# A layer of a graph network: eight blocks' products four steps sooner, four blocks normed beforehand instead of twelve, node loads behind the first gathers

## What was changed

- A new `run_product` replaces `run` for the product side (`relative`, `select`, `edge_high`, `edge_low`, `normalise`, transposes, both products, the adds, the stores): for blocks 0 to 7 each of these stages runs four steps sooner than its lag says; in the four steps after, these stages have nothing; from block 8 on they run where they did.
- ACT norms four blocks instead of twelve ahead of the pipeline; blocks 4 to 11 are normed in its steps. The node statistics of all twelve blocks stay ahead of the pipeline on DVE, in another order.
- SP loads four node blocks and one group of edge attributes at once; the next node blocks wait until the gathers of groups 0 and 1 have landed.
- POOL norms group 1 after two of the four gathers of group 2, and makes two constants later. DVE works out the scales of edge group 0 before the last steps of the window starts.
- The split of b2 into three parts moves from ahead of the pipeline into DVE's step 4, its spreading into ACT's step 7.

```diff
--- before.py
+++ after.py
@@ -59,13 +59,16 @@
 ZERO_DMAS = NODES // 125 * D // ZERO
 G_STEPS = 10
 G_DENSE = 4
-assert X_EARLY >= EARLY and UB % Z_SLOTS == UB % EA_SLOTS == AHEAD % Z_SLOTS == UP % V_SLOTS == 0
+assert X_EARLY == EARLY == 12 and UB % Z_SLOTS == UB % EA_SLOTS == AHEAD % Z_SLOTS == UP % V_SLOTS == 0
 
 B2_TAIL = 12
 B2_LAG = 9
 B2_POOL_LAG = 8
 
 
+FORWARD = 8
+EARLIER = 4
+NORMED = 4
 GATHER_LEAD = 3
 Z_LAG = 5
 SUM_LAG = 7
@@ -290,6 +293,15 @@
             if not isinstance(i, int) or 0 <= i * U + c < N_BLOCKS:
                 stage(i, c)
 
+        def run_product(stage, i, c, lag):
+
+            i, c = i + (c - lag) // U, (c - lag) % U
+            if isinstance(i, int) and -EARLIER <= i * U + c < FORWARD:
+                if i * U + c < FORWARD - EARLIER:
+                    stage(0, i * U + c + EARLIER)
+            elif not isinstance(i, int) or 0 <= i * U + c < N_BLOCKS:
+                stage(i, c)
+
         def is_last(i, c):
             return isinstance(i, int) and i * U + c == LAST
 
@@ -387,10 +399,15 @@
             with nc.allow_non_contiguous_dma(reason="124 elements once"):
                 nc.sync.dma_start(dst_i[1:EP, 0:1], dst_rows[0:EP - 1, EC - 1:EC]).then_inc(s_dst, 16)
 
-            for c in range(0, X_EARLY, 2):
-                load_x(sp, 0, c)
-                if c < 2 * AHEAD:
-                    load_attr(c // 2, c // 2)
+            load_x(sp, 0, 0)
+            load_attr(0, 0)
+            load_x(sp, 0, 2)
+            for g in range(2):
+                for half in range(2):
+                    sp.wait_ge(xs_gathered[g][half], 32)
+                load_attr(g + 1, g + 1)
+                load_x(sp, 0, 4 + 4 * g)
+                load_x(sp, 0, 6 + 4 * g)
 
             start_regs = [sp.alloc_register(f"window_start{w}") for w in range(WINS)]
 
@@ -500,8 +517,6 @@
             nc.gpsimd.memset(b2_ones[:], 1.0).then_inc(s_pool, 1)
             for w in range(WINS):
                 iota(base[:, :, w], [[2 * BLOCK, UP]], first=TILES * CUTS[w])
-            iota(offs[:], [[1, TILES], [TILES, WP]])
-            iota(g_col_t[:], [[1, 128]]).then_inc(s_pool, 1)
 
             def gather(slot, use, j):
 
@@ -574,20 +589,26 @@
             def step(i, c):
                 run_edges(gather_ahead, i, c, -GATHER_LEAD)
                 if (c - RELATIVE_LAG) % 2 == 1:
-                    run(relative, i, c, RELATIVE_LAG)
+                    run_product(relative, i, c, RELATIVE_LAG)
                 run_edges(normalise_edges, i, c, Z_LAG)
                 if (c - B2_POOL_LAG) % BATCH == 0 and not (isinstance(i, int) and i * U + c - B2_POOL_LAG >= N_BLOCKS - B2_TAIL):
-                    run(add_b2, i, c, B2_POOL_LAG)
+                    run_product(add_b2, i, c, B2_POOL_LAG)
 
             pool.wait_ge(s_ind, 16)
-            for g in range(AHEAD):
+            for g in range(2):
                 for j in range(TILES):
                     gather(g, 0, j)
-                if g > 0:
-                    normalise_early(g - 1)
+            normalise_early(0)
+            gather(2, 0, 0)
+            gather(2, 0, 1)
+            normalise_early(1)
+            gather(2, 0, 2)
+            gather(2, 0, 3)
+            iota(offs[:], [[1, TILES], [TILES, WP]])
+            iota(g_col_t[:], [[1, 128]]).then_inc(s_pool, 1)
             for c in range(GATHER_LEAD):
                 gather_ahead(0, c)
-            normalise_early(AHEAD - 1)
+            normalise_early(2)
 
             def in_any_order():
                 with pool.Fori(0, G_ROUNDS) as t:
@@ -711,6 +732,7 @@
             ve.tensor_tensor(gap[:, 0, 0:STARTS - 1], row[:, 1:STARTS], row[:, 0:STARTS - 1], ALU.subtract)
             dve.wait_ge(s_pool, 6)
             ve.tensor_tensor(gap[:, 1, 0:STARTS - 1], row[:, 0:STARTS - 1], reach[:, 0:STARTS - 1], ALU.subtract)
+            early_edge_scales(0)
             link(ve.scalar_tensor_tensor(out=low[:, 1:2], in0=ps_b[0:1, 0:1], scalar=0.5, in1=low[:, 2:3],
                                          op0=ALU.is_gt, op1=ALU.add))
             link(ve.tensor_reduce(low[:, 0:1], gap[:, :, 0:STARTS - 1], AX.XY, ALU.max))
@@ -718,36 +740,37 @@
             ve.scalar_tensor_tensor(out=flag[:], in0=low[:, 0:1], scalar=WIN_EDGES + 0.5, in1=low[:, 1:2],
                                     op0=ALU.is_gt, op1=ALU.add).then_inc(s_flag, 1)
 
-            def early_nodes(k):
-                for c in range(k * BATCH, (k + 1) * BATCH):
+            def early_nodes(blocks):
+                for c in blocks:
                     last = node_stats(0, c)
-                last.then_inc(s_early, 1)
-
-            early_edge_scales(0)
-            early_nodes(0)
+                    if c % BATCH == BATCH - 1:
+                        last.then_inc(s_early, 1)
+
+            def split_b2():
+                dve.wait_ge(s_prm, 64)
+                link(ve.tensor_copy(b2_part[:, 0, :], b2_sb[:, 0, :]))
+                link(ve.tensor_tensor(b2_sb[:, 1, :], b2_sb[:, 0, :], b2_part[:, 0, :], ALU.subtract))
+                link(ve.tensor_copy(b2_part[:, 1, :], b2_sb[:, 1, :]))
+                link(ve.tensor_tensor(b2_sb[:, 2, :], b2_sb[:, 1, :], b2_part[:, 1, :], ALU.subtract))
+                dve.wait_ge(s_pool, 6)
+                link(ve.tensor_scalar(b2_mix[:], b2_part[:, 0, :], b2_mask[:, 0:1], None, ALU.mult))
+                link(ve.scalar_tensor_tensor(out=b2_mix[:], in0=b2_part[:, 1, :], scalar=b2_mask[:, 1:2], in1=b2_mix[:],
+                                             op0=ALU.mult, op1=ALU.add))
+                ve.scalar_tensor_tensor(out=b2_mix[:], in0=b2_sb[:, 2, :], scalar=b2_mask[:, 2:3], in1=b2_mix[:],
+                                        op0=ALU.mult, op1=ALU.add).then_inc(s_b2, 1)
+
+            early_nodes((0, 1, 2, 3))
+            early_edge_stats(1)
             early_sum(0)
-            early_edge_stats(1)
+            early_edge_scales(1)
             early_scales(0)
-            early_edge_scales(1)
-            early_nodes(1)
+            early_nodes((4, 5))
             early_sum(1)
+            early_nodes((6, 7, 8, 9))
+            early_edge_stats(2)
+            early_edge_scales(2)
+            early_nodes((10, 11))
             early_scales(1)
-
-            dve.wait_ge(s_prm, 64)
-            link(ve.tensor_copy(b2_part[:, 0, :], b2_sb[:, 0, :]))
-            link(ve.tensor_tensor(b2_sb[:, 1, :], b2_sb[:, 0, :], b2_part[:, 0, :], ALU.subtract))
-            link(ve.tensor_copy(b2_part[:, 1, :], b2_sb[:, 1, :]))
-            link(ve.tensor_tensor(b2_sb[:, 2, :], b2_sb[:, 1, :], b2_part[:, 1, :], ALU.subtract))
-            dve.wait_ge(s_pool, 6)
-            link(ve.tensor_scalar(b2_mix[:], b2_part[:, 0, :], b2_mask[:, 0:1], None, ALU.mult))
-            link(ve.scalar_tensor_tensor(out=b2_mix[:], in0=b2_part[:, 1, :], scalar=b2_mask[:, 1:2], in1=b2_mix[:],
-                                         op0=ALU.mult, op1=ALU.add))
-            ve.scalar_tensor_tensor(out=b2_mix[:], in0=b2_sb[:, 2, :], scalar=b2_mask[:, 2:3], in1=b2_mix[:],
-                                    op0=ALU.mult, op1=ALU.add).then_inc(s_b2, 1)
-
-            early_edge_stats(2)
-            early_nodes(2)
-            early_edge_scales(2)
             early_scales(2)
             early_sum(2)
 
@@ -826,18 +849,20 @@
                                  x_t[:, c, :, :].rearrange("p j f -> p (j f)"), ALU.add).then_inc(o_ready, 1)
 
             def step(i, c):
+                if isinstance(i, int) and i * U + c == 4:
+                    split_b2()
                 run(rows_stats, i, c)
-                run(add, i, c, ADD_LAG)
+                run_product(add, i, c, ADD_LAG)
                 batch_ended = c % BATCH == 0
                 if batch_ended:
                     run(reciprocals, i, c, 1)
-                run(add_b2, i, c, B2_LAG)
+                run_product(add_b2, i, c, B2_LAG)
                 if (c - SELECT_LAG) % 2 == 1:
-                    run(select, i, c, SELECT_LAG)
+                    run_product(select, i, c, SELECT_LAG)
                 if batch_ended:
                     run(node_factor, i, c, 1)
                 if (c - LOW_LAG) % 2 == 1:
-                    run(edge_low, i, c, LOW_LAG)
+                    run_product(edge_low, i, c, LOW_LAG)
                 if batch_ended:
                     run(offsets, i, c, 1)
                 if (c - SUM_LAG) % BATCH == 0:
...
@@ -1002,38 +1030,40 @@
             early_edge_std(0)
             early_nodes(0)
             early_edge_std(1)
-            normalise(0, 0)
-            normalise(0, 1)
+            for c in range(3):
+                normalise(0, c)
             early_nodes(1)
-            for c in range(2, 6):
-                normalise(0, c)
             early_edge_std(2)
+            normalise(0, 3)
             early_nodes(2)
-            for c in range(6, EARLY):
-                normalise(0, c)
-            act.wait_ge(s_prm, 64)
-            act.wait_ge(s_b2, 1)
```

(40 more changed lines are left out.)

## The computation

```python
def _layernorm(x, axis=-1, eps=1e-05):
    m = jnp.mean(x, axis=axis, keepdims=True)
    v = jnp.var(x, axis=axis, keepdims=True)
    return (x - m) / jnp.sqrt(v + eps)
...
    h = jnp.maximum(_layernorm(x, axis=-1), 0.0)
...
    msg = jax.nn.relu(h[src] + edge_attr)
    agg = jax.ops.segment_sum(msg, dst, num_segments=x.shape[0])
    g = (1.0 + eps) * h + agg
    g = jax.nn.relu(g @ W1 + b1)
    return x + g @ W2 + b2
```

## Where the time went without the edit

| quantity | value |
|---|---|
| time, median of 3 runs | 625.41 us (624.95 to 625.82) |
| the profiled execution's own time | 624.51 us |
| its span | 622.8 us |
| PE busy | 569.7 us (91%) |
| ACT busy | 569.2 us (91%) |
| DVE busy | 534.8 us (86%) |
| POOL busy | 393.4 us (63%) |
| ACT, norm of h_t (`normalise`), 784 instructions on 196 blocks | 321.6 us |
| POOL, one indirect gather, mean | 1014 ns |
| gathered rows, median from issue to landing | 3.5 us |
| DMA engines, mean over the span | 260 GB/s |

### One profiled run, no edit

How to read it: one execution, slowest core, us unless ns; L and a number is a source line. 1 busy time by engine, 2 the same in 40 slices (tenths; PEclk the granted TensorE clock), 3 DMA queues, 4 the chain that set the end, 5 groups by cost and what they waited for, 6 DMA issues and landing times.

```text
span 622.8 us, 15742 instructions
## 1 busy us (share of the span) xinstructions
PE 569.7 (91%) x3631; PEld 456.1 (73%) x3631; DVE 534.8 (86%) x1377; ACT 569.2 (91%) x1332; POOL 393.4 (63%) x617
## 2 busy tenths in 40 slices
PE   1008999999999999999999999999999999999997
PEld 0006787788787787887887887877887878878886
DVE  4847999899999899899899899898898898998874
ACT  1575599999999999999999999999999999999993
POOL 7669867757666766766686776766766677632100
PEclk9999999999999999999999999999999999999999
DMA  8467789988989989988888989989889889886424
GB/s 258 141 190 225 234 278 284 298 273 280 292 285 292 301 264 289 295 271 295 282 259 296 301 265 291 292 269 294 285 266 306 284 270 306 262 250 207 128 102 158
DMA packets 123885, 162.22 MB, mean 260 GB/s; under 512 B 19987, under 2 KB 58128, under 8 KB 123852
## 3 DMA queue, kind: packets, MB, share of 16 engines
q10 hardware_dynamic: 53122, 99.67, 48.3%
q1 hardware_dynamic: 64458, 49.32, 26.1%
q0 software_dynamic: 6272, 12.86, 6.9%
HBM read 97.39 MB, written 64.40 MB: 260 GB/s over the span
## 4 chain that ended last, share of the span: by engine, by line
PE 64%; DVE 13%; issue 6%; ACT 6%; POOL 4%; ACTq 3%; DMA 2%; DVEq 0%; SPq 0%; POOLq 0%
PE ps_u L1101 22%; PE ps_o L1111 21%; PE ps_h L1094 10%; PE ps_h L1086 8%; DVE sel L805 4%; DVE stats L634 3%; PE ps_o L1107 2%; ACT hT L976 2%; DVE m_lo L795 2%; ACT m_hi L971 2%; POOL xs_t L508 2%; ACTq L943 1%; ACTq L366 1%; POOL z_t L525 1%; ACT h_t L963 1%
## 5 line engine op out<-in xcount | busy, mean ns | idle before, releaser
L963 ACT ACTIVATE h_t<-x_t,nbias,rstd 128x128 f32<-128x128 f32 x784 | 321.6, 490 | 3.0 <-DVE nbias L784 2.4
L1111 PEld LDWEIGHTS ps_o<-w_sb,uT 128*128 128x128 f32 x1568 | 205.4, 191 | 81.8 <-issue 71.3
L508 POOL DMA_INDIRECT xs_t<-in_x,ind_t x196 | 198.8, 1014 | 41.6 <-issue 37.4
L1101 PE MATMUL ps_u<-hT,w_sb 128*128 128x512 f32 x392 | 207.2, 610 | 5.9 <-ACT hT L976 4.0
L1111 PE MATMUL ps_o<-w_sb,uT 128*128 128x128 f32 x1568 | 206.3, 275 | 0.0
L825 DVE TENSOR_TENSOR o_t<-ps_o,x_t 128x512 f32<-128x512 f32 x196 | 133.5, 681 | 60.9 <-PE ps_o L1111 58.0
L1086 PE MATMUL ps_h<-ident,h_t 128*128 128x128 f32 x784 | 118.6, 274 | 34.6 <-issue 34.6
L634 DVE BATCH_NORM_STATS2 stats<-x_t 128x6 f32<-128x256 f32 x392 | 146.8, 416 | 0.0
L981 ACT ACTIVATE uT<-ps_u,b_sb 128x512 f32<-128x512 f32 x196 | 133.0, 679 | 2.9 <-PE ps_u L1101 2.9
L1094 PE MATMUL ps_h<-sel,m_hi 128*128 128x344 f32 (+1 forms) x392 | 125.4, 334 | 0.3 <-DVE m_lo L795 0.3
L976 ACT ACTIVATE hT<-ps_h 128x512 f32<-128x512 f32 x196 | 115.6, 590 | 5.0 <-PE ps_h L1094 4.7
(11 more groups left out here) (83 smaller groups left out, 252.0 us busy)
## 6 DMA issues: line engine op xcount, KB each, us to landing
out<-o_t ACTq DMA_DIRECT2D x97, 512.0 KB
x_t<-in_x ACTq DMA_DIRECT2D x91, 512.0 KB, 5.5
v_t<-msgs SPq DMA_DIRECT2D x294, 66.0 KB
msgs<-z_t SPq DMA_DIRECT2D x48, 264.0 KB
ea_t<-in_edge_attr SPq DMA_DIRECT2D x48, 256.0 KB, 5.4
xs_t<-in_x,ind_t POOLq DMA_INDIRECT x196, 3.5
x_t<-in_x SPq DMA_DIRECT2D x6, 512.0 KB, 10.1
ind_t<-in_indices SPq DMA_DIRECT2D x43, 4.0 KB, 5.2
```

The source lines that it names most:

```text
L508: pool.indirect_dma_start(out=xs_t[:, slot, j, :], out_offset=None, in_=x, in_offset=bass.IndirectOffsetOnAxis(ap=ind_t[:, slot, 0, j:j + ...
L963: last = sc.activation(h_t[:, c % H_SLOTS, j, :], x_t[:, c, j, :], ACT.Relu, bias=nbias[:, k, o + j:o + j + 1], scale=rstd[:, k, o + j:o + ...
L1101: te.matmul(ps_u[c % 2][:], w1_sb[:], hT[:, c % 4, :], start=True, stop=True).then_inc(psu_ready, 1)
L1111: last = te.matmul(ps[:, 128 * j:128 * j + 128], uT[:, c % 4, 128 * j:128 * j + 128], w2_sb[:], start=(j == 0 and not b2_by_pe(i, c)), sto ...
```

## Timing with the edit

New time over old: 0.9928, so faster.

The changed kernel takes 620.51 us (620.21 to 621.79, median of 4 runs) where the kernel before took 625.18 us beside it: ratio 0.9928, 95% interval 0.9911 to 0.9946, so 4.7 us faster. Measured a second time it took 619.74 us (median of 8 runs), ratio 0.9916 (0.9895 to 0.9937).

A forecast was written before the change was run, and what follows sets the result against it. It took ScalarE to bound the kernel from about 80 us, TensorE level with it. 9 us from the sooner start, less 2 and 3, plus 2 to 3 from gathers, gave 6.5 us: 619 us, range 613.5 to 624.5.

The forecast's parts named there:

- The time, 619 us within 613.5 to 624.5: Whole kernel: predicted 619 us, range 613.5 to 624.5; faster by over 0.2% with a chance of 0.82.
- the sum: Whole kernel: 9 us won, less 2 and 3 us, about 4; with 2 to 3 us from gathers, 6.5 us.
- ScalarE bounds the kernel, and its idle time in the ramp is what can be won: ScalarE bounds from about 80 us, TensorE level with it; ScalarE's 16.6 us idle from 45 to 81 us can be won.
- 9 us from the sooner start of TensorE: Ramp: without eight norms in front, TensorE starts near 36 us instead of 45.09, winning 9 us.
- 3 us lost in the gap: Four steps without product: TensorE waits for blocks 8 to 11 to be normed, costing 3 us.
- 2 us off because GpSimd limits: Ramp: GpSimd, busy 10.96 and 10.94 us of 12, takes 2 us off the gain; block 8 needs its gathers and windows.
- 2 to 3 us from sooner gathers: Prologue: fewer queued loads let the first group's last gather land some 2 us sooner, adding 2 to 3 us of gain.
- The way to the other side: Ramp: block 8 no sooner, a third of 13 us of norms falls where ScalarE is full; near 629 us; slower: 0.09.

## Looking back

### Why the prediction was right in its time and wrong in its main reason

The main cause of the gain is that the edge groups come through sooner, and it needs two parts of the change at once. One is the new prologue (node loads behind the first gathers, another order on VectorE and GpSimd, the split of b2 later), which lets GpSimd begin its pipeline at about 30 us instead of 36.5. The other is norming four blocks instead of twelve ahead of the pipeline, so that ScalarE's program sooner reaches the standard deviations that the norm of edge group 3 needs (the group with the messages of blocks 8 to 11): with both parts they are computed at 34 us instead of 44. With both, but without the shift (the product side of blocks 0 to 7 four steps sooner), the kernel took 618.1 us (0.9875 of the kernel before), less than the changed kernel with its 620.5 us. The four norms alone took 625.35 us (1.0010). The prologue alone took 623.5 us (0.9974): GpSimd then began at 30.4 us and waited 5.4 us for those deviations, which stood behind twelve norms. With the prologue put back, shift and four norms took 624.96 us (0.9998). All these are runs. That the norm of edge group 3 is the link is read from their traces: among the kernels without the shift the time goes with its start (38.03 us in the fastest, 43.23 to 44.84 us in the others). No run moved that norm alone.

- *The time, 619 us within 613.5 to 624.5.* Measured 620.51, and 619.74 a second time. That the sum came so near is in part luck: it counted too much for TensorE's sooner start and too little for GpSimd, and the two errors nearly cancel.
- *ScalarE bounds the kernel, and its idle time in the ramp is what can be won.* Right as a bound and in rough size: up to 81 us it was busy 42.2 us before and 46.7 us after, a difference of 4.5 us beside a measured gain of 4.7 us; after that ScalarE and TensorE run nearly full in both kernels. But the count does not explain the whole: without the shift it was 45.8 us, only 3.6 us more than before, beside a gain of 7.4 us.
- *9 us from the sooner start of TensorE, as the term that carries the sum.* This step failed. The start was sooner than said (first messages added at 33.85 us instead of 46.50, 12.6 us), and 4.7 us were gained. With the shift taken out they were added at 39.48 us and the kernel took 618.1 us, not more. With the old prologue put back they were added at 40.05 us, still 6.5 us sooner than before, and nothing was gained (624.96 us). With twelve norms kept, taking the shift out of the new prologue gave 623.50 us instead of 625.90, again no loss. So TensorE's start alone does not set the time; in the changed kernel it is followed by waits, 2.1 us for the messages of the third pair of blocks (pair 2) and 3.5 us behind block 7.
- *3 us lost in the gap, the four steps in which the product side has nothing.* Right in size, short in kind: TensorE idles 3.5 us for ScalarE's copy of block 8, then runs at half clock (granted clock 0.50) to 75 us. Filling its idle time with six products whose results are not used gave 618.65 us with the clock at 1.00, so the low clock accounts for some 1 to 2 us; the intervals touch, so this size is not settled.
- *2 us off because GpSimd limits.* Right in direction, far too small: with the old prologue, where GpSimd begins at 36.9 us, the whole gain is gone. It was booked as a correction of the sum and is the bound of the ramp: in the kernel before, the chain of waits that ended last goes through GpSimd's gathers and norms from 47 to 58 us. It had a second part that the sum did not see: the shift puts the wait of pair 2 for its windows ahead of the norm of group 3 in GpSimd's program, so that this norm starts at 42.98 us instead of 38.03. Whether this or the gap is what the shift loses is not shown.
- *2 to 3 us from sooner gathers.* About right for the loads: issued all at once the kernel took 622.27 us, 1.8 to 2.5 us more, and GpSimd began at 33.04 us instead of 30.24. What was missed is the other half of the prologue's 6.3 us, the order on VectorE, which in the kernel before made GpSimd wait 3.4 us for the scales of group 2.
- *The way to the other side: GpSimd and the messages pace the ramp as before.* This is near what happened with the old prologue put back, but at 624.96 us, not at 629.

### What to carry to other kernels

The ramp of this pipeline was set by the slowest chain through all of its engines, and a stage that was computed early did harm because a small result for that chain (the deviations of one edge group) stood behind it in the same engine's program. So look in the ramp for the engine that is nearly always busy, and follow what it waits for back to the program position that holds it; after the change, look again, for the chain may run elsewhere. An engine's sooner start is not yet a gain. When a change moves several things, undo them one by one and in pairs: here two parts gave 0 and 0.3% alone and 1.2% together, and the part after which the change is named gained nothing in any of three pairs (618.1 us without it beside 620.5 with it, 623.5 beside 625.9, 625.35 beside 624.96).

### What the runs showed of the hardware

- In the changed kernel TensorE was busy 0.64 us from 65 to 67 us and idle from 67 to 69 us; the granted clock was then 0.50 (the 1.2 GHz level) from 69 to 75 us, although TensorE worked without a break from 71 us on. With the idle time filled by further products it was 1.00 throughout. A 128x344 product with the high part of the messages took 0.64 us at the low level and 0.35 to 0.41 us at the full one. The Trainium skill, page "TensorE: Matmul & The Clock Gate", Part 1, says that a gate lets only part of the clock pulses through depending on how busy the array has lately been; this trace agrees.
- The column of the granted clock does not show every such stretch: the first products after the long idle time of the prologue, at 33.85 us, took 0.63 us for 128x344, while the column says 1.00 there.
- A store of 264 KB on SyncE's (SP's) queue, issued about 2 us after 1,280 KB of loads on the same queue, held the next store for 5.7 us; with those loads issued some 12 us earlier it was at most 3.2 us. The Trainium skill, page "DMA: Bandwidth & Descriptors", section "Queues, rings and completion order", says that on each DMA engine the descriptors of one such queue are consumed in order; the two traces agree with it, but no run here put the loads on another queue, so the order in the queue is not separated from the load on the DMA engines as a whole.
